# A gated cross-attention block with a mixture of experts: key operand loaded by four transfers, routing per pair, transfers placed in the sequence

### What does this kernel compute?

```python
def attention(query, key, value, Wq, bq, Wk, bk, Wv, bv, Er):    # query = layernorm(x), key = value = ctx
    q, k, v = heads(query @ Wq.T + bq), heads(key @ Wk.T + bk), heads(value @ Wv.T + bv)   # (8, 16, 256, 8)
    Srel = _skew(einsum('bhsd,ld->bhsl', q, Er))
    attn = softmax(where(causal, (einsum('bhsd,bhtd->bhst', q, k) + Srel) / sqrt(8), -inf))
    return merge(einsum('bhst,bhtd->bhsd', attn, v))

def ffn(x, ...):                                       # x: (2048, 128)
    scores = softmax(x @ gate_w.T)                     # 15 experts
    topk_w, topk_idx = top_k(scores, 3)
    topk_w = topk_w / (sum(topk_w) + 1e-20)
    comb = zeros((2048, 15)).at[arange, topk_idx].add(topk_w)
    h = einsum('td,efd->etf', x, fc1_w) + fc1_b        # 256 rows per expert: 128 values, 128 gates
    a = gelu(h[..., 128:]) * h[..., :128] * geglu_mult
    y = einsum('etd,te->td', einsum('etf,edf->etd', a, fc2_w) + fc2_b, comb)
    return y + shared_expert(x)                        # 256 wide, same form

x = x + tanh(g_xattn) * attention(layernorm(x), ctx, ctx, ...)
x = x + tanh(g_ffn) * ffn(layernorm(x), ...)
```

### What does the change do?

- `q_kb`, its mask and VectorE's step `qkey` are gone. GpSimd zeroes `q_key` once (`kclear`), and for each item four transfers write rows j, j+4, j+8, ... of its column block j (`keyq`). They wait until the key scores two items back are done.
- Routing runs once per pair of items: `prob` and `route` treat four groups of 128 positions instead of two.
- SyncE's transfers are steps of the list (`qstore`, `kstore`, `rep`, `keyq`, `keyk`, `ctx`, `xrest`, `wconst`), and `ORDER` is new throughout.
- TensorE's waits for the two shared PSUM banks are derived from the list (`bank_uses`, `take_bank`): each use waits for the use before it on that bank.

The core of the diff, with the start of the new list and its end:

```diff
 ORDER = """
...
+memset:0 stats1:0 vs:0 v:0 ql:0 tr1:0 xnT:0 qh:0 stats1:1 q:0 rowm:0 kclear:0 ln1:0 k:0 kh:0 xnT:1 kl:0 relm:0 M:0:0
+M:0:1 M:0:2 M:0:3 M:0:4 tr1:1 M:0:5 M:0:6 qh:1 ln1:1 q:1 M:0:7 qstore:0 ql:1 M:0:8 mask:0 k:1 ctx:2 rowm:1 M:0:9
+M:0:10 w1prep:0 M:0:11 w1prep:1 rep:0 w1prep:2 M:0:12 M:0:13 ln1:2 w1prep:3 M:0:14 w1prep:4 wconst:0 w1prep:5
+w1prep:6 M:0:15 mtr:0 qstore:1 stats1:2 w1prep:7 xrest:0 w1prep:8 w1prep:9 ln1:3 rep:1 w1prep:10 tr1:2 mask:1 keyq:0
+w1prep:11 mT:0 kl:1 w1prep:12 relm:1 q:2 stats1:3 ln1:4 M:1:0 M:1:1 kstore:0 M:1:2 M:1:3 ql:2 M:1:4 w1prep:13 kh:1
+M:1:5 keyk:0 xnT:2 qh:2 k:2 M:1:6 M:1:7 w1prep:14 kh:2 M:1:8 w1prep:15 T:0:0 T:0:1 qstore:2 kl:2 rep:2 M:1:9 M:1:10
+M:1:11 T:0:2 M:1:12 M:1:13 mask:2 v:1 M:1:14 kstore:1 ln2:0 T:0:3 rowm:2 keyq:1 M:1:15 T:0:4 vs:1 T:0:5 T:0:6 T:0:7
+relm:2 stats1:4 T:0:8 tr1:3 keyk:1 mtr:1 xnT:3 PV:0:1 mT:1 ln1:5 qh:3 ctx:3 M:2:0 T:0:9 q:3 M:2:1 M:2:2 M:2:3 ql:3
...
+down:2 comb:6 combT:6 combT:7 comb:7 route:3 up:3:0 y:2 up:3:1 up:3:2 up:3:3 up:3:4 up:3:5 up:3:6 up:3:7 up:3:8
+up:3:9 out:2 up:3:10 up:3:11 up:3:12 up:3:13 up:3:14 up:3:15 up:3:16 down:3 y:3 out:3
 """
...
+def bank_uses():
+    bank_of = {"tr1": "front", "q": "front", "k": "front", "v": "front", "mtr": "misc", "tr2": "misc", "gate": "misc",
+               "comb": "misc", "y": "misc"}
+    before, last = {}, {"front": None, "misc": None}
+    for step in STEPS:
+        name = "front" if step[0] == "up" and step[2] == 0 else bank_of.get(step[0])
+        if name:
+            before[step] = last[name]
+            last[name] = step
+    return before
...
+            def load_key_queries(b):
+                p = b % 2
+                sp.wait_ge(q_stored[p], 32 * (b // 2 + 1))
+                if b == 0:
+                    sp.wait_ge(keys_cleared, 1)
+                if b >= 2:
+                    sp.wait_ge(st_done, NTILE * (b - 1))
+                image = q_dram[p].rearrange("c (r g) s -> (c r) (g s)", g=G)
+                for j in range(HG):
+                    sp.dma_start(q_key[j:96:HG, p, j * G * S:(j + 1) * G * S], image[j::HG]).then_inc(key_loaded[p], 16)
+
             def load_keys(b):
                 p = b % 2
-                if b:
-                    sp.wait_ge(key_ready, b)
-                sp.dma_start(q_kb[:, :], q_dram[p].rearrange("c (r g) s -> (c r) (g s)", g=G)).then_inc(kb_loaded, 16)
...
-            store_q(0)
-            load_rep(0)
-            store_k(0)
-            load_keys(0)
-            store_q(1)
-            store_k(1)
-            load_rep(1)
-            load_x(2, B, x_loaded)
...
-                if name == "ql" and b >= 2:
+                if name == "qstore":
                     store_q(b)
-                if name == "kl" and b >= 2:
+                if name == "kstore":
                     store_k(b)
+                if name == "rep":
                     load_rep(b)
-                    load_keys(b - 1)
-                if name == "vs" and b >= 1 and b + 2 < B:
-                    sp.wait_ge(v_ready, b + 1)
-                    load_ctx(b + 2)
+                if name == "keyq":
+                    load_key_queries(b)
+                if name == "keyk":
+                    load_keys(b)
+                if name == "xrest":
+                    load_x(2, B, x_loaded)
...
+                if name == "kclear":
+                    nc.gpsimd.memset(q_key[0:96, :, :].rearrange("p r c -> p (r c)").bitcast(F32), 0.0)\
+                        .then_inc(keys_cleared, 1)
...
-            def route(b):
-                dve.wait_ge(probs_ready, b + 1)
+            def route(i):
+                dve.wait_ge(probs_ready, i + 1)
...
-                for t in range(NT):
+                for t in range(N4):
                     ins = nc.vector.max(top[:, t, :], padded[:, t, :])
...
-                if name == "qkey":
-                    dve.wait_ge(kb_loaded, 16 * (b + 1))
-                    if b >= 2:
-                        dve.wait_ge(st_done, NTILE * (b - 1))
-                    for c in range(HG):
-                        ins = nc.vector.tensor_scalar(q_key[0:96, b % 2, c * G * S:(c + 1) * G * S], q_kb[:, :],
-                                                      jm_s[:, c:c + 1], None, ALU.mult)
-                    ins.then_inc(key_ready, 1)
...
+            def take_bank(step):
+                if BEFORE[step]:
+                    kind, n = BEFORE[step][0:2]
+                    if kind == "up":
+                        pe.wait_ge(act_ready, EX * (n + 1))
+                    else:
+                        pe.wait_ge({"tr1": xnT_ready, "q": q_ready, "k": k_ready, "v": v_ready, "mtr": mT_ready,
+                                    "tr2": x2_ready, "gate": logits_ready, "comb": combT_ready, "y": out_ready}[kind],
+                                   n + 1)
...
```

More of the change, by code:

```diff
@@ L40 @@
 ORDER = """
[L41 to L75, removed]
@@ L76 @@
-x2l:7 tr2:7 x2h:7 up:2:6 gate:7 up:2:7 logit:7 up:2:8 prob:7 up:2:9 up:2:10 up:2:11 up:2:12 up:2:13 up:2:14 up:2:15
-up:2:16 down:2 route:7 comb:7 combT:7 up:3:0 y:2 out:2 up:3:1 up:3:2 up:3:3 up:3:4 up:3:5 up:3:6 up:3:7 up:3:8
-up:3:9 up:3:10 up:3:11 up:3:12 up:3:13 up:3:14 up:3:15 up:3:16 down:3 out:3 y:3
+memset:0 stats1:0 vs:0 v:0 ql:0 tr1:0 xnT:0 qh:0 stats1:1 q:0 rowm:0 kclear:0 ln1:0 k:0 kh:0 xnT:1 kl:0 relm:0 M:0:0
+M:0:1 M:0:2 M:0:3 M:0:4 tr1:1 M:0:5 M:0:6 qh:1 ln1:1 q:1 M:0:7 qstore:0 ql:1 M:0:8 mask:0 k:1 ctx:2 rowm:1 M:0:9
@@ new lines @@
+relm:2 stats1:4 T:0:8 tr1:3 keyk:1 mtr:1 xnT:3 PV:0:1 mT:1 ln1:5 qh:3 ctx:3 M:2:0 T:0:9 q:3 M:2:1 M:2:2 M:2:3 ql:3
+M:2:4 T:0:10 qstore:3 tr1:4 xnT:4 kstore:2 rowm:3 M:2:5 T:0:11 M:2:6 PV:0:0 evac:0:1 rep:3 T:1:0 stats1:5 k:3 M:2:7
+M:2:8 w1prep:16 otr:0:1 norm:0:1 ln2:1 evac:0:0 T:1:1 otr:0:0 T:1:2 norm:0:0 kl:3 T:1:3 kh:3 M:2:9 w2load:0 stats2:0
+T:1:4 T:1:5 M:2:10 T:1:6 v:2 vs:2 T:1:7 M:2:11 M:2:12 evac:1:1 PV:1:1 T:1:8 qh:4 relm:3 q:4 keyk:2 ctx:4 otr:1:1
+M:2:13 ql:4 T:1:9 M:2:14 tr2:0 T:1:10 norm:1:1 keyq:2 T:1:11 M:2:15 x2h:0 w2prep:0 qstore:4 k:4 x2l:0 w2prep:1
@@ new lines @@
+w2prep:2 mask:3 kstore:3 M:3:0 w2prep:3 mtr:2 M:3:1 w2prep:4 M:3:2 M:3:3 mT:2 rowm:4 M:3:4 kl:4 keyq:3 kh:4 PV:1:0
+evac:1:0 w2prep:5 norm:1:0 M:3:5 rep:4 otr:1:0 stats2:1 v:3 T:2:0 w2prep:6 T:2:1 T:2:2 M:3:6 T:2:3 mask:4 gate:0
+vs:3 M:3:7 M:3:8 ctx:5 w2prep:7 keyk:3 T:2:4 M:3:9 tr1:5 M:3:10 w2prep:8 T:2:5 T:2:6 stats1:6 qstore:5 xnT:5 M:3:11
+T:2:7 logit:0 T:2:8 M:3:12 M:3:13 tr2:1 T:2:9 relm:4 M:3:14 x2h:1 M:3:15 qh:5 ln1:6 T:2:10 PV:2:1 q:5 T:2:11 M:4:0
+evac:2:1 M:4:1 M:4:2 x2l:1 M:4:3 M:4:4 logit:1 ql:5 gate:1 M:4:5 PV:2:0 w2prep:9 M:4:6 mtr:3 M:4:7 k:5 w2prep:10
@@ new lines @@
+prob:0 M:4:8 mT:3 rep:5 kl:5 evac:2:0 M:4:9 kstore:4 M:4:10 kh:5 w2prep:11 norm:2:1 v:4 otr:2:1 vs:4 M:4:11 M:4:12
+route:0 T:3:0 T:3:1 T:3:2 M:4:13 T:3:3 T:3:4 w2prep:12 otr:2:0 keyk:4 T:3:5 T:3:6 relm:5 T:3:7 PV:3:1 w2prep:13
+w2prep:14 evac:3:1 norm:2:0 T:3:8 w2prep:15 comb:0 T:3:9 M:4:14 M:4:15 otr:3:1 norm:3:1 w2prep:16 combT:0 combT:1
+comb:1 T:3:10 rowm:5 T:3:11 stats2:2 ln2:2 PV:3:0 up:0:0 evac:3:0 up:0:1 norm:3:0 keyq:4 otr:3:0 up:0:2 up:0:3 tr2:2
+up:0:4 up:0:5 up:0:6 up:0:7 stats1:7 up:0:8 x2h:2 up:0:9 up:0:10 up:0:11 ln2:3 stats2:3 up:0:12 kstore:5 x2l:2
@@ new lines @@
+up:0:13 up:0:14 up:0:15 up:0:16 tr1:6 keyq:5 M:5:0 ln1:7 mtr:4 xnT:6 M:5:1 M:5:2 ql:6 mask:5 ctx:6 q:6 M:5:3 M:5:4
+mT:4 down:0 qh:6 T:4:0 M:5:5 M:5:6 T:4:1 M:5:7 M:5:8 k:6 kh:6 logit:2 M:5:9 T:4:2 gate:2 T:4:3 M:5:10 M:5:11
+qstore:6 M:5:12 rep:6 y:0 kl:6 out:0 T:4:4 M:5:13 M:5:14 T:4:5 T:4:6 tr2:3 T:4:7 kstore:6 rowm:6 x2h:3 tr1:7 T:4:8
+T:4:9 PV:4:1 relm:6 evac:4:1 M:5:15 x2l:3 xnT:7 keyk:5 T:4:10 otr:4:1 T:4:11 M:6:0 M:6:1 keyk:6 mtr:5 mT:5 M:6:2
+M:6:3 v:5 M:6:4 vs:5 M:6:5 norm:4:1 PV:4:0 gate:3 M:6:6 evac:4:0 qh:7 qstore:7 q:7 M:6:7 ql:7 otr:4:0 M:6:8 logit:3
@@ new lines @@
+T:5:0 M:6:9 T:5:1 M:6:10 norm:4:0 stats2:4 M:6:11 T:5:2 T:5:3 prob:1 T:5:4 M:6:12 k:7 route:1 T:5:5 mask:6 M:6:13
+T:5:6 ctx:7 T:5:7 T:5:8 T:5:9 M:6:14 T:5:10 ln2:4 kl:7 T:5:11 mask:7 comb:2 PV:5:1 PV:5:0 v:6 kh:7 relm:7 rep:7
+keyq:6 evac:5:1 evac:5:0 M:6:15 otr:5:1 combT:2 otr:5:0 comb:3 vs:6 norm:5:1 norm:5:0 combT:3 up:1:0 up:1:1 tr2:4
+up:1:2 up:1:3 up:1:4 up:1:5 up:1:6 up:1:7 x2l:4 up:1:8 x2h:4 up:1:9 up:1:10 up:1:11 rowm:7 kstore:7 mT:6 mtr:6
+up:1:12 up:1:13 up:1:14 up:1:15 up:1:16 M:7:0 keyq:7 ln2:5 M:7:1 stats2:5 gate:4 M:7:2 M:7:3 logit:4 down:1 M:7:4
@@ new lines @@
+M:7:5 M:7:6 y:1 out:1 T:6:0 M:7:7 M:7:8 T:6:1 M:7:9 keyk:7 M:7:10 tr2:5 M:7:11 T:6:2 x2h:5 M:7:12 M:7:13 T:6:3 T:6:4
+M:7:14 T:6:5 M:7:15 ln2:6 T:6:6 ln2:7 x2l:5 T:6:7 logit:5 mT:7 prob:2 v:7 mtr:7 T:6:8 T:6:9 route:2 gate:5 PV:6:1
+evac:6:1 vs:7 norm:6:1 T:6:10 T:6:11 T:7:0 T:7:1 norm:6:0 T:7:2 stats2:6 T:7:3 norm:7:1 otr:6:1 T:7:4 T:7:5 PV:6:0
+evac:6:0 T:7:6 T:7:7 comb:4 combT:4 otr:6:0 T:7:8 T:7:9 comb:5 T:7:10 x2l:6 combT:5 norm:7:0 T:7:11 stats2:7 PV:7:1
+PV:7:0 otr:7:1 tr2:6 otr:7:0 evac:7:1 evac:7:0 x2h:6 up:2:0 gate:6 up:2:1 up:2:2 up:2:3 logit:6 up:2:4 up:2:5 up:2:6
```

(129 more changed lines are left out.)

### Where does the old version spend its time?

One profiled execution on the slowest core, in us unless ns is written; L12 is line 12 of the kernel. 1 busy time (PEld: TensorE's weight loads), 2 busy tenths in 40 slices (PEclk: granted clock), 3 DMA queues, 4 the chain that ended last, 5 costly groups with the idle time before them and its releaser, 6 DMA issues.

```text
span 377.7 us, 8957 instructions
## 1 busy us (share of the span) xinstructions
PE 312.3 (83%) x3376; PEld 199.3 (53%) x3376; DVE 283.1 (75%) x690; ACT 191.2 (51%) x363; POOL 186.2 (49%) x185
## 2 busy tenths in 40 slices
PE   0534599866499998998798989999999999999994
PEld 0312379755377864444586944444887444334441
DVE  6483999889498898897888778885865776657651
ACT  1210118444155755567455456465666667546551
POOL 2255294920019196674758486754001654615552
PEclk9999999989599999999999899999999999999999
DMA  3359535425501150000161600010100000010000
GB/s 101 73 173 254 232 82 125 117 48 132 159 3 38 41 126 0 3 2 0 52 161 27 148 2 0 2 43 1 31 5 3 1 2 0 1 30 0 1 2 28
...
## 3 DMA queue, kind: packets, MB, share of 16 engines
...
## 4 chain that ended last, share of the span: by engine, by line
PE 48%; DVE 20%; DMA 10%; issue 6%; ACT 6%; DVEq 4%; SPq 3%; POOL 2%; POOLq 0%; ACTq 0%
PE ot L760 4%; PE rows L713 3%; PE st L734 3%; PE st L743 3%; PE st L690 3%; PE rows L690 3%; PE st L692 3%; PE rows L692 3%; PE st L691 3%; PE rows L691 3%; DVE work L668 3%; DVEq L488 3%; PE rows L714 3%; DMA oh_s<-in_onehot 2%; DVE negmax L612 2%
## 5 line engine op out<-in xcount | busy, mean ns | idle before, releaser
L380 POOL TENSOR_TENSOR work<-work 128x512 f16<-128x512 f32 x68 | 80.0, 1180 | 63.9 <-ACT work L405 63.8
L365 POOL TENSOR_TENSOR q_rel<-q_rep,qm_s 96x512 f16<-96x512 f16 x64 | 73.9, 1188 | 18.6 <-PE st L743 11.4
L441 ACT ACTIVATE p_s<-st 128x512 f32<-128x512 f32 x96 | 55.1, 596 | 46.4 <-PE st L743 45.8
L713 PE MATMUL rows<-er_s,q_rel 72*128 72x16 f16 (+15 forms) x256 | 47.9, 248 | 21.0 <-DVE negmax L612 15.5
L612 DVE TENSOR_REDUCE negmax<-rows 128x2 f32<-128x32 f32 (+15 forms) x128 | 52.8, 434 | 15.0 <-PE rows L714 14.2
L337 POOL TENSOR_TENSOR rstd<-var,half_s 128x2 f32<-128x2 f32 x16 | 12.4, 777 | 100.6 <-DVE var L497 100.6
L714 PE MATMUL rows<-k_h,q_row 128*128 128x16 f16 (+15 forms) x256 | 48.0, 248 | 0.0
L405 ACT CAST work<-work 128x512 f16<-128x512 f32 x68 | 41.6, 612 | 11.3 <-DVE work L674 10.1
L743 PE MATMUL st<-q_key,k_key 97*128 97x128 f16 x384 | 39.2, 225 | 8.2 <-DMA q_key<-max_dram 8.2
L734 PE MATMUL st<-q_rel,er_s 100*128 100x64 f16 x768 | 40.4, 196 | 2.2 <-ACT p_s L441 2.0
L713 PEld LDWEIGHTS rows<-er_s,q_rel 72*128 72x128 f16 x256 | 25.1, 107 | 32.4 <-DVE negmax L612 22.7
...
## 6 DMA issues: line engine op xcount, KB each, us to landing
...
```

Of the source, the lines that this page charges most:

```text
L365: ins = nc.gpsimd.tensor_tensor(q_rel[0:96, b % 2, 2 * n:2 * n + 2, :].rearrange("p h (n i) -> p h n i", i=QI), q_rep[:, b % 2, 2 * n * S: ...
L380: nc.gpsimd.tensor_tensor(act_parts[:, e % LAG, 1, :], act2[:, e % 2, :], act_parts[:, e % LAG, 0, :], ALU.subtract).then_inc(act_split, 1)
L441: nc.scalar.activation(p_s[:, half + kt, m, :], st[n % 2][:, :], ACT.Exp).then_inc(exp_ready, 1)
L713: mm(o, q_rel8[:, p, 128 * blk:128 * blk + 128], er8_s[:, u:u + L], start=(c == 0), stop=False)
```

### What were the times without the change?

| | |
|---|---|
| time, median of 3 | 379.09 us |
| profiled execution, its own time | 379.47 us |
| its span | 377.7 us |
| TensorE matmul (PE) busy | 312.3 us, 83% |
| VectorE (DVE) busy | 283.1 us, 75% |
| ScalarE (ACT) busy | 191.2 us, 51% |
| GpSimd (POOL) busy | 186.2 us, 49% |
| TensorE's granted clock, mean | 0.977 |
| chain that ended last | PE 48%, DVE 20%, DMA 10%, issue 6%, ACT 6% |

### What was expected?

The prediction took TensorE to bound the kernel from 140 us on, so that gains lay mostly in the first 120 us. Its sum was 379.1 - 4 - 2 - 4, about 369 us, with 358 to 380 as the range.

### What happened to the run time?

The kernel now needs 2.6% less time.

The kernel after takes 369.63 us (median of 4, 368.24 to 369.97) beside 378.65 us for the kernel before (median of 4, 378.12 to 379.36). The ratio is 0.9742, with a 95% interval of 0.9716 to 0.9769, which is about 9.8 us; the two medians themselves lie 9.0 us apart. TensorE does the same work, 312.3 us busy in both; its span falls from 377.7 to 368.2 us, so the gain is TensorE's idle time, 65.4 us before and 55.9 after.

What follows compares the result with a forecast made beforehand.

Steps and rivals of the forecast that it cites:

- VectorE's lighter load: Where VectorE sets the pace: masked query copy (13.4 us) and some 6 us of routing go; a fifth gained, 4 us.
- The wait for the maxima: Row maxima's small transfer took 7.08 us, TensorE waiting; replicated queries issued well ahead of it give 4 us back.
- The weights ahead of the second item: Weights leave before the second item's queries: first item's row scores resume sooner, second item's queries come later; 2 us kept.
- The side that was feared: Second item's row scores held over 9.25 us, pairwise routing just ahead of the experts: about 384 us; chance of slower 0.16.

### Why the time was right and its reasons were only partly so

**The main cause.** The gain of about 9.8 us comes from the new sequence, which needs VectorE's lighter load to run as it does. The lighter load alone gained nothing that could be measured, and the new sequence was not run with the old ways of loading. With everything of the change kept but the sequence, the kernel took 384.7 us, 1.2% more than the kernel before, and the third item's row maxima, which go to DRAM and come back for its key scores, were again 8.5 us late. Most of the gain lies where the old sequence put a crowd of transfers, and the steps that need them, on one spot: from 88 to 98.5 us SyncE issued the replicated queries, the key operands, the maxima and the second expert weights, and TensorE waited 8.2 us for the maxima. Between 80 and 120 us TensorE works 35.7 us after the change and 28.8 before. With only three steps of the new sequence put back to their old places (two loads ahead of the maxima, and VectorE's masked queries eight row-score tiles earlier), the kernel took 379.87 us beside 381.52 before it: about 2.1 of the 2.6% were gone. So these places are needed for the gain; that mending this spot alone in the old sequence would bring it is not shown.

**The wait for the maxima: right in place, wrong in manner.** The prediction counted 4 us back from it, because the replicated queries would be issued well ahead of the maxima. They are issued behind them (97.8 against 92.1 us), and the maxima land in 2.2 us instead of 7.1. Nor is the wait worth its length by itself: with only the maxima sent first in the old kernel, the wait fell from 8.2 to 2.6 us and the time stayed (379.4 beside 379.9 us), since VectorE then stood waiting for the queries behind them. The new sequence also moves the use of those queries ten row-score tiles later, and the second expert weights out of the crowd. With the maxima first and that use later, but the weights left where they were, the old kernel got worse (389.7 beside 381.5 us): ScalarE waited 6.6 us for the weights, and the masked copies, moved with that use, met GpSimd's work. The stretch from 80 to 120 us gave 7.0 us where 4 were counted.

**VectorE's lighter load: the step that failed.** The prediction took a fifth of 19 us as gain, 4 us. VectorE lost 21.9 us (283.1 to 261.2), but in the old sequence no gain from that was measured: the keys by four transfers alone gave 378.3 beside 379.9 us, with an interval from 2.2 us less to 0.4 more, and the whole change without the sequence was slower. A nearly full VectorE in one stretch (18.66 of 20 us) was read as the path, where the next stretch ended on a transfer all the same. The lighter load is not idle either. With copies of the same size put back on VectorE where the keys are loaded, which made it as busy as in the kernel before (282.8 us), the new kernel took 396.1 us, and with the routing item by item 385.6 us, both more than the old kernel. A part of that is no load but collision with GpSimd: the copies took 21.6 us instead of 13.4, and 8.0 us of waiting stood at one place where the routing ran into GpSimd's masks. So the load makes the sequence possible, and the sequence makes the time.

**The weights ahead of the second item: no gain where it was counted.** The prediction said that the first item's row scores would resume sooner once the first expert weights left early, and the second item's come later, and kept 2 us. Both happened, for another reason and at another price. The first item's row scores end at 41.3 us instead of 43.3. The weights had not held them: in the kernel before they landed at 43.2 and 44.5 us, when these row scores were as good as done. What held them was the rest of x, on which VectorE waited 4.8 us for the third item's statistics, a step that the new sequence puts behind these row scores:

```profile
L492 DVE BATCH_NORM_STATS2 stats<-x_s 128x6 f32<-128x128 f32 x32 | 7.7, 282 | 5.1 <-DMA x_s<-in_x 4.8
```

The second item's row scores begin at 49.3 us instead of 43.1, kernel before and then after:

```profile
43.14 0.22 PE L713 MATMUL rows<-er_s,q_rel 72*128 72x16 f16 x1
```

```profile
49.33 0.17 PE L731 MATMUL rows<-er_s,q_rel 72*128 72x16 f16 x1
```

TensorE works 14.01 us of the first 40 before and 14.05 after; between 40 and 60 us it works 3.0 us less (13.42 against 16.44), and 2.0 of them come back by 80 us. The early weights may pay later: the first are issued at 20.9 instead of 34.7 us, and the second at 77.2 instead of 98.5, out of the crowd. That link was not run by itself.

**The side that was feared.** The prediction's way to about 384 us was that the second item's row scores would be held by more than 9.25 us and that pairwise routing would stand just ahead of the experts. The first came to 6.2 us, most of it made up by 80 us, as told above. The second does cost in the old places: TensorE's transposes of the routing's result waited 0.2 us in the kernel before, 2.4 us after the change and 4.1 us with the change's ways of doing things in the old sequence. It is a few us at most, and less than what the sequence gives.

**The sum.** 4 + 2 + 4 came near the measured 9.8 us by luck in its parts. TensorE's work shows nothing gained by 80 us, where the 2 us were counted, and 7.0 us between 80 and 120 us; the 4 us for VectorE's load were not found by themselves in any run; another 4.2 us came between 120 and 280 us, where the prediction expected nothing. That later part was not taken apart.
